# Sandwich transformer layer on eight cores: ScalarE rounds the GELU row in four strided passes, VectorE turns it block by block, and the last row tile is finished by halves

### Which function is being tuned?

```python
x = x + _layernorm(attn(_layernorm(x), Wqkv, bqkv, Wo, bo))
x = x + _layernorm(ffn(_layernorm(x), w1, b1, w2, b2))

def ffn(x, w1, b1, w2, b2):
    h = bitlinear(x, w1, b1)              # 1024 -> 4096
    h = jax.nn.gelu(h, approximate=False)
    return bitlinear(h, w2, b2)           # 4096 -> 1024

def bitlinear(x, w, b):                   # rows to 8 bits, weights to -1, 0, 1
    x = x * rsqrt(mean(x * x) + 1e-5)     # by row
    s = 127.0 / clip(max(abs(x)), 1e-5)   # by row
    xq = clip(round(x * s), -128, 127) / s
    return xq @ weight_quant(w).T + b
```

### Which lines change?

ScalarE now rounds the row, in four passes of 128x1024. Pass `j` takes every fourth run of 64 columns (16 runs), which are the columns that one block of the turn needs, so that VectorE turns in four instructions, each behind its pass. The squares are taken in two parts, columns 0 to 2047 after the GELU of block 4 and the rest after the last; their output goes to `gq` and no longer to `gsq`. VectorE works out the scale ahead of `y_add`; two of the turns stand ahead of the first column block of the next tile and two behind it. The last three passes that take off the rounding constant stand after blocks 5, 6 and 6 in place of 5, 6 and 7. SyncE issues the DMAs of a turned block as soon as it is turned. For the last tile half of these DMAs are issued by ScalarE, TensorE does columns 0 to 511 of the w2 product and then the rest, and VectorE and two queues bring the result out by halves. Left out below are the declarations of a tile with the constant 1536, of two columns of scalars and of the semaphores `gcR`, `fRh` and `oStZ`.

```diff
@@ -91,12 +92,12 @@
         mvf = [tile(ctx, "mvf%d" % i, [128, 2]) for i in range(2)]
         cy = [tile(ctx, "cy%d" % i, [128, 1]) for i in range(6)]
         k2 = [tile(ctx, "k2_%d" % i, [128, 1]) for i in range(6)]
-        two = tile(ctx, "two", [128, 14])
-        ry, rz, ra, rf, rg, ssg, k1 = ([two[:, 2 * n + i:2 * n + i + 1] for i in range(2)] for n in range(7))
+        two = tile(ctx, "two", [128, 18])
+        ry, rz, ra, rf, rg, ssg, k1, ssh, gca = ([two[:, 2 * n + i:2 * n + i + 1] for i in range(2)] for n in range(9))
         pts = tile(ctx, "pts", [128, 8])
         pt = [pts[:, i:i + 1] for i in range(8)]
         sv = tile(ctx, "sv", [128, 10])
-        cf, amx, mcl, rcl, cca, ccb, gmx, gcl, grc, gca = (sv[:, i:i + 1] for i in range(10))
+        cf, amx, mcl, rcl, cca, ccb, gmx, gcl, grc = (sv[:, i:i + 1] for i in range(9))
 
         with ExitStack() as actx:
             xs = [tile(actx, "xs%d" % i, [128, E]) for i in range(4)]
...
@@ -188,6 +189,10 @@
             if q < 32:
                 return w1scr[:, 512 * q:512 * q + 512]
             return w2scr[:, 512 * (q - 32):512 * (q - 32) + 512]
+
+        def rows_out(j):
+            r0 = 32 * (j // 4)
+            return dout.rearrange("(h r) e -> h r e", h=16)[4 * (j % 4):4 * (j % 4) + 4, r0:r0 + 32, :]
 
         def x_pair(T):
             return dx[128 * T:128 * T + 128, :].rearrange("(r c p) e -> p c r e", r=8, c=8)
...
@@ -274,22 +279,29 @@
                     load_o(it + 3)
                 q = it - 1
                 if 0 <= q < nt:
-                    sp.wait_ge(SM["gqT"], q + 1)
                     if q == 0:
                         sp.wait_ge(SM["oF"], 16 * nst)
                     if q >= 2:
                         sp.wait_ge(SM["fR"], q - 1)
-                    for j in range(4):
-                        for b in range(4):
+                    for b in range(4):
+                        sp.wait_ge(SM["gqT"], 4 * q + b + 1)
+                        for j in range(4 if q < nt - 1 else 2):
                             sp.dma_start(out=gT[q % 2][32 * b:32 * b + 32, 32 * j:32 * j + 32, :],
                                          in_=gsq[32 * j:32 * j + 32, 1024 * b:1024 * b + 1024]
                                          ).then_inc(SM["gL%d" % j], 16)
                 a = it - 3
-                if 0 <= a < nt:
+                if 0 <= a < nt - 1:
                     sp.wait_ge(SM["oR"], a + 1)
                     sp.dma_start(out=rows(dout, a), in_=fb[a % 2][:]).then_inc(SM["oSt%d" % (a % 2)], 16)
+            for half in range(2):
+                sp.wait_ge(SM["oR"], nt + half)
+                for h in range(2):
+                    sp.dma_start(out=rows(dout, nt - 1)[h, :, 512 * half:512 * half + 512],
+                                 in_=fb[(nt - 1) % 2][32 * h:32 * h + 32, 512 * half:512 * half + 512]
+                                 ).then_inc(SM["oStZ"], 16)
             sp.wait_ge(SM["oSt0"], 8 * nt)
-            sp.wait_ge(SM["oSt1"], 8 * nt)
+            sp.wait_ge(SM["oSt1"], 8 * nt - 16)
+            sp.wait_ge(SM["oStZ"], 128)
 
         def pool_prog(g):
             own = Own(g, SM["gO"])
...
@@ -354,8 +366,8 @@
                     own.wait()
                     g.tensor_tensor(ra[y % 2][:], pt[6][:], rz[y % 2][:], ALU.mult).then_inc(SM["pRz"], 1)
                 if 0 <= b < nt:
-                    g.wait_ge(SM["sQ"], b + 1)
-                    own.done(g.tensor_scalar(pt[7][:], ssg[b % 2][:], 1.0 / FF, EPS, ALU.mult, ALU.add))
+                    g.wait_ge(SM["sQ"], 2 * b + 2)
+                    own.done(g.tensor_scalar(pt[7][:], ssg[b % 2][:], ssh[b % 2][:], EPS, ALU.add, ALU.add))
                     own.wait()
                     g.tensor_tensor(rg[b % 2][:], pt[7][:], nh, ALU.pow).then_inc(SM["pRg"], 1)
...
@@ -514,6 +526,17 @@
                                 t.wait_ge(SM["oE"], nt)
                             if c >= 1:
                                 t.wait_ge(SM["fE"], c)
+                        if c == nt - 1:
+                            half = ch // 4
+                            for kt in range(8 * (ch % 4), 8 * (ch % 4) + 8):
+                                ins = t.matmul(pF[:, 512 * half:512 * half + 512], gT[c % 2][:, :, kt],
+                                               w2[:, kt, 512 * half:512 * half + 512],
+                                               start=(kt == 0), stop=(kt == 31))
+                            if ch == 3:
+                                ins.then_inc(SM["fRh"], 1)
+                            if ch == 7:
+                                ins.then_inc(SM["fR"], 1)
+                            continue
                         for kt in range(4 * ch, 4 * ch + 4):
                             for half in range(2):
                                 ins = t.matmul(pF[:, 512 * half:512 * half + 512], gT[c % 2][:, :, kt],
...
@@ -609,6 +632,22 @@
                 part = gT[q % 2][:, 32 * j:32 * j + 32, :]
                 s.activation(part, part.bitcast(F16), ACT.Identity, bias=mmag[:, 0:1]).then_inc(SM["gQ"], 1)
 
+            def square(b, lo, hi, acc):
+                s.wait_ge(SM["gE"], 8 * b + hi // 512)
+                if b >= 1:
+                    s.wait_ge(SM["gqT"], 4 * b)
+                s.activation(gq[:, lo:hi].bitcast(BF16), hb[:, lo:hi], ACT.Square, scale=1.0 / 64.0,
+                             accum_out=acc[:]).then_inc(SM["sQ"], 1)
+
+            def quant_g(b, j):
+                if j == 0:
+                    s.wait_ge(SM["sQ"], 2 * b + 2)
+                    s.wait_ge(SM["gcR"], b + 1)
+                src = hb[:].rearrange("p (k b f) -> p k b f", b=4, f=64)[:, :, j, :]
+                dst = gq[:].rearrange("p (k b f) -> p k b f", b=4, f=64)[:, :, j, :]
+                s.activation(dst, src, ACT.Identity, bias=pmag[:, 0:1],
+                             scale=gca[b % 2][:, 0:1]).then_inc(SM["gR"], 1)
+
             def abs_z(y):
                 s.wait_ge(SM["dZ"], y + 1)
                 s.activation(yb[:], zb[y % 5][:], ACT.Abs, bias=mvz[y % 2][:, 0:1],
...
@@ -667,16 +706,31 @@
                                      ACT.Gelu).then_inc(SM["gE"], 1)
                     if c == 3 and y < nt:
                         abs_z(y)
-                    if 0 <= q < nt and c >= 4:
+                    if c == 4 and 0 <= b < nt:
+                        square(b, 0, 2048, ssg[b % 2])
+                    if 0 <= q < nt and 4 <= c < 7:
                         center_g(q, c - 4)
+                    if 0 <= q < nt and c == 6:
+                        center_g(q, 3)
                 if y < nt:
                     evac_u(y)
                 if 0 <= b < nt:
-                    s.wait_ge(SM["gE"], 8 * b + 8)
+                    square(b, 2048, FF, ssh[b % 2])
                     for j in range(4):
-                        if b >= 1:
-                            s.wait_ge(SM["gL%d" % j], 64 * b)
-                    s.activation(gsq[:], hb[:], ACT.Square, accum_out=ssg[b % 2][:]).then_inc(SM["sQ"], 1)
+                        quant_g(b, j)
+                if b == nt - 1:
+                    for j in range(4):
+                        s.wait_ge(SM["gqT"], 4 * b + j + 1)
+                        for i in range(2, 4):
+                            s.dma_start(out=gT[b % 2][32 * j:32 * j + 32, 32 * i:32 * i + 32, :],
+                                        in_=gsq[32 * i:32 * i + 32, 1024 * j:1024 * j + 1024]
+                                        ).then_inc(SM["gL%d" % i], 16)
+            for half in range(2):
+                s.wait_ge(SM["oR"], nt + half)
+                for h in range(2, 4):
+                    s.dma_start(out=rows_out(nt - 1)[h, :, 512 * half:512 * half + 512],
+                                in_=fb[(nt - 1) % 2][32 * h:32 * h + 32, 512 * half:512 * half + 512]
+                                ).then_inc(SM["oStZ"], 16)
 
         def vector_prog(v):
             own = Own(v, SM["vO"])
...
@@ -767,6 +822,27 @@
                 own.wait()
                 v.bn_aggr(mvf[a % 2][:], bnf[:]).then_inc(SM["dF"], 1)
 
+            def f_last(a):
+                f, m, r = fb[a % 2], mvf[a % 2], rf[a % 2]
+                v.wait_ge(SM["oSt%d" % (a % 2)], 16 * (a // 2))
+                for half in range(2):
+                    v.wait_ge(SM["fRh" if half == 0 else "fR"], 1 if half == 0 else a + 1)
+                    cols = slice(512 * half, 512 * half + 512)
+                    own.done(v.scalar_tensor_tensor(f[:, cols], pF[:, cols], k2[a % 6][:, 0:1], b2b[:, cols],
+                                                    ALU.mult, ALU.add))
+                    own.wait()
+                    own.done(v.bn_stats(bnf[:, 6 * half:6 * half + 6], f[:, cols]))
+                own.wait()
+                v.bn_aggr(m[:], bnf[:]).then_inc(SM["dF"], 1)
+                v.wait_ge(SM["pRf"], a + 1)
+                own.done(v.scalar_tensor_tensor(cf[:], m[:, 0:1], r[:, 0:1], cy[a % 6][:], ALU.mult, ALU.add))
```

(54 more changed lines are left out.)

### What does the profiler show before the change?

How to read it: one execution, slowest core, us unless ns; L and a number is a source line. 1 busy time by engine, 2 the same in 40 slices (tenths; PEclk the granted TensorE clock), 3 DMA queues, 4 the chain that set the end, 5 groups by cost and what they waited for, 6 DMA issues and landing times.

```text
span 3042.2 us, 55373 instructions; the slowest of 8 cores (3026.7 to 3042.2 us)
## 1 busy us (share of the span) xinstructions
PE 2830.7 (93%) x18246; PEld 1500.1 (49%) x18434; DVE 2586.0 (85%) x4096; ACT 1639.1 (54%) x1942; POOL 514.8 (17%) x1088
## 2 busy tenths in 40 slices
PE   3999999999868999999999999999999999999996
PEld 1444444444434555555555555555555555555553
DVE  2688788888678999999999999999999899999984
ACT  2788798999764344344444444434434434434432
POOL 2111111111001111211211211211111111121110
PEclk9999999999979999999999999999999999999998
DMA  9798877777773222222222222222222222222212
GB/s 164 193 230 230 214 186 199 196 206 189 173 223 84 66 75 78 65 77 77 66 76 74 70 74 74 72 72 77 72 70 76 74 68 74 79 66 76 74 44 55
DMA packets 332380, 335.13 MB, mean 110 GB/s; under 512 B 231872, under 2 KB 246208, under 8 KB 329664
## 3 DMA queue, kind: packets, MB, share of 16 engines
q1 hardware_dynamic: 280720, 217.74, 27.0%
q10 hardware_dynamic: 27648, 75.51, 9.0%
q0 software_dynamic: 23728, 38.32, 5.9%
HBM read 197.21 MB, written 75.50 MB: 90 GB/s over the span
## 4 chain that ended last, share of the span: by engine, by line
DVE 47%; PE 27%; issue 16%; ACT 5%; DMA 2%; DVEq 2%; SPq 0%; POOL 0%; another core or an unknown queue 0%; ACTq 0%; POOLq 0%
PE pj L389 14%; DVE gsq L862 7%; PE pj L400 7%; DVE gm L838 5%; DVE hb L833 5%; DVE gq L855 5%; DVE sv L807 3%; DVE zb L795 2%; DVE fb L785 2%; DVE fb L762 2%; DVE yb L774 2%; PE pF L519 1%; DVE bnz L800 1%; ACT gT L610 1%; ACT hb L666 1%
## 5 line engine op out<-in xcount | busy, mean ns | idle before, releaser
L505 PE MATMUL pH<-w,uT 128*128 128x512 fp8e4 x4096 | 972.3, 381 | 73.7 <-DVE hb L833 64.5
L519 PE MATMUL pF<-w,gT 128*128 128x512 fp8e4 x4096 | 969.7, 380 | 12.4 <-ACT gT L610 10.4
L666 ACT ACTIVATE hb<-hb 128x512 f32<-128x512 f32 x512 | 320.1, 625 | 1159.2 <-DVE hb L833 1159.2
L519 PEld LDWEIGHTS pF<-w,gT 128*128 128x128 bf16 x4096 | 586.8, 143 | 337.6 <-issue 19.7
L505 PEld LDWEIGHTS pH<-w,uT 128*128 128x128 bf16 x4096 | 392.8, 98 | 570.4 <-issue 134.2
L389 PE MATMUL pj<-tT,wq 128*128 128x512 bf16 x1929 | 463.1, 384 | 26.8 <-issue 13.1
L833 DVE SCALAR_TENSOR_TENSOR hb<-pH,two,b1b 128x512 f32<-128x512 f32 x512 | 379.4, 741 | 21.9 <-PE pH L505 14.7
L838 DVE TENSOR_REDUCE gm<-hb 128x1 f32<-128x512 f32 x512 | 346.3, 676 | 35.0 <-ACT hb L666 34.7
L389 PEld LDWEIGHTS pj<-tT,wq 128*128 128x128 bf16 x2048 | 189.6, 99 | 226.2 <-issue 24.1
L610 ACT ACTIVATE gT<-gT,mmag 128x1024 bf16<-128x1024 f16 x256 | 290.3, 1134 | 17.0 <-DMA gT<-gsq 17.0
L400 PE MATMUL pj<-wq,tT 128*128 128x512 bf16 x1019 | 235.9, 384 | 11.9 <-DMA wq<-wqT 7.6
(11 more groups left out here) (97 smaller groups left out, 2899.7 us busy)
## 6 DMA issues: line engine op xcount, KB each, us to landing
gT<-gsq SPq DMA_DIRECT2D x1024, 64.0 KB, 2.0
wst<-w1T ACTq DMA_DIRECT2D x64, 512.0 KB, 6.6
wst<-w2T ACTq DMA_DIRECT2D x64, 512.0 KB, 6.6
xb<-x SPq DMA_DIRECT2D x64, 512.0 KB
out<-fb SPq DMA_DIRECT2D x64, 512.0 KB
xs<-x POOLq DMA_DIRECT2D x112, 256.0 KB, 7.0
vscr<-vn SPq DMA_DIRECT2D x128, 128.0 KB, 6.7
vh<-vscr SPq DMA_DIRECT2D x128, 128.0 KB, 7.1
```

The source lines that it names most:

```text
L505: ins = t.matmul(pH[:, n % 3, :], uT[b % 2][:, et, :], w1[:, et, 512 * ch:512 * ch + 512], start=(et == 0), stop=(et == 7))
L519: ins = t.matmul(pF[:, 512 * half:512 * half + 512], gT[c % 2][:, :, kt], w2[:, kt, 512 * half:512 * half + 512], start=(kt == 0), stop=(k ...
L666: s.activation(hb[:, 512 * c:512 * c + 512], hb[:, 512 * c:512 * c + 512], ACT.Gelu).then_inc(SM["gE"], 1)
```

### How long did it take before?

| | before |
|---|---|
| three runs | 3102.87 us median (3044.84 to 3112.92) |
| the profiled execution | 3043.79 us, span of its slowest core 3042.2 us |
| PE, DVE, ACT busy over the span | 93%, 85%, 54% |
| window 1500 to 2500 us: PE, DVE, ACT busy | 969.2, 909.8, 444.7 us |
| window 2960 to 3043 us: PE, DVE, ACT busy | 52.5, 37.4, 17.4 us |
| rounding of the row on VectorE (L855) | 2353 ns, once a tile |
| turning of the row on VectorE (L862) | 3722 ns, once a tile |
| chain that ended last | VectorE 47%, TensorE 27%, issue 16%, ScalarE 5% |

### Faster or slower?

The kernel now needs 3.0% less time.

| | before | after |
|---|---|---|
| seven runs of each | 3102.16 us median, lowest 3038.88 | 2949.37 us median, lowest 2945.39 |
| ratio of the times | | 0.9704, 95% interval 0.9676 to 0.9733 |
| span of the profiled execution | 3042.2 us | 2947.8 us |
| period of a tile in the second stage | 32.8 us | 31.6 us |
| from the start of the last w1 product to the end | 64.2 us | 46.4 us |

In some executions of either kernel one half of the chip ran slower; the ratio leaves them out, and the medians do not. By the ratio the change is faster by 3.0%. The spans differ by 94.4 us: the last w1 product starts at 2977.98 us before and at 2901.40 us after (76.6 us), and what follows it is 17.8 us shorter. The period is taken from the distance of the transposes in front of proj_y, over 49 tiles before (1608.08 us) and 51 after (1609.57 us).

The account below looks back on a forecast made before the run. TensorE was taken as all but full, held up by VectorE's order; 3044 - 48 (steady tiles) - 11 (end) = 2985 us, forecast as 2987 us, range 2965 to 3052.

Parts of the forecast that it names:

- TensorE's wait for VectorE: Second stage: TensorE waits for column blocks VectorE brings out of PSUM, 0.95 us a tile, 61 us over 64 tiles.
- the forecast of 48: Steady tiles of the second stage: TensorE's wait falls from 0.95 to about 0.2 us, 0.75 x 64 = 48 us.
- The next tile's blocks: Second and third column blocks of the next tile come 0.6 to 0.9 us earlier, leaving TensorE about 0.2 us wait.
- The parts: Per tile: last GELU about 1 us later, last square about 1.8, GpSimd wait about 1, four passes about 4.5, turn pieces about 1 each.
- ScalarE was to take the rounding: Second stage: the 2.35 us rounding moves from VectorE to ScalarE, busy 44%, as four passes of about 4.5 us.
- the chain of square, power, scale and ScalarE's passes: Strongest opposite case: next tile's blocks wait; 2 us late means TensorE waits about 2 us a tile, 3100 us; slower 0.08.
- The end: After the steady tiles: 11 us saved, from earlier transfers on two queues and the row leaving by halves.
- The first w2 product of the last tile: At the end, sixteen transfers start with the first block turned and share two queues: about 6 us off.
- VectorE's work behind the matmuls: At the end, the row leaving by halves saves some 2 us of VectorE work.
- the matmuls themselves: Last tile's matmuls of 16.94 us stay as they are.
- the store: Leaving by halves saves about 3 of the 10 us from VectorE's last instruction to the end.

Follow-up runs that it names:

- the old ending: Changed kernel with the last tile multiplied, normed and stored as in the kernel before, its transfers and store all by SyncE's queue: ratio 0.9738.

### Why was the prediction right in direction and too small in size?

The prediction was 2987 us, a gain of 57 us over the 3044 us of the profiled execution, of which 48 in the steady tiles and 11 at the end (their sum gives 2985). A gain of more than 2% was given a chance of 0.4, and no change beyond 2% one of 0.52. The changed kernel took 2949.37 us in the median and was 3.0% faster by the ratio. The spans differ by 94.4 us, 76.6 in the steady tiles and 17.8 at the end. The time fell below the forecast range of 2965 to 3052 us.

**Main cause.** TensorE is the engine that sets the period of a tile, 31.5 us when nothing stops it. Before the change something did: the path from the last GELU of a tile, through the square (ScalarE), the power (GpSimd), the scale (VectorE), rounding and turn, to the moment when VectorE has brought the first three column blocks of the next tile out of PSUM. TensorE has three buffers and cannot start the sixth w1 product before that. From the end of the last GELU to the third block the path took 21.8 us before and 19.5 us after (means over 54 tiles). The last GELU itself came 0.9 us later, so the third block left 1.4 us sooner, 1.1 us in the tiles shown here. That is just enough: TensorE's wait fell from 1.28 us a tile to 0.03 us, and the period from 32.8 to 31.6 us; 64 tiles make 77 to 80 us of it.

Before the change two branches ended together ahead of the scale, in the tile at 2000 us at 2004.74 us (power) and 2004.80 us (VectorE's own row work, `y_add` in it):

```profile
2004.19 0.55 POOL L360 TENSOR_TENSOR two<-pts,nhalf 128x1 f32<-128x1 f32 x1
...
2004.66 0.14 DVE L843 TENSOR_REDUCE sv<-gm 128x1 f32<-128x8 f32 x1
...
2004.97 0.21 DVE L846 TENSOR_SCALAR sv<-sv,two 128x1 f32<-128x1 f32 x1 [0.17 <-DVE sv L843]
```

Over 54 tiles they ended 0.05 us apart on the mean. So a shorter square alone would have met VectorE's branch (read from these rows, not run), and the changed kernel with the square put back into one pass, the scale still ahead of `y_add`, gained nothing (ratio 1.0029). By these rows the two steps need each other.

The wait can be computed from the timelines. Take the transposes in front of proj_y (pG) as the zero of TensorE's clock in a tile. Undisturbed, the sixth w1 product starts 21.17 us later, and a block frees its buffer some 0.14 us after VectorE's instruction ends. What is over is the wait:

| kernel | third block out, us after pG | wait | 31.53 + wait | distance of two tiles in the timeline |
|---|---|---|---|---|
| before | 22.25 | 1.22 | 32.75 | 32.76 |
| changed | 21.15 | 0.12 | 31.65 | 31.65 |
| changed, squares in one pass | 22.52 | 1.49 | 33.02 | 33.02 |
| changed, ScalarE rounds in one pass | 22.05 | 1.02 | 32.55 | 32.55 |
| changed, VectorE rounds | 23.67 | 2.64 | 34.17 | 34.18 |

The table is read from single tiles near 2000 us; the means over the stage are up to 0.2 us off them. Over 54 tiles the sixth w1 product starts 22.45 us after pG before and 21.20 us after, so the waits are 1.28 and 0.03 us, and 31.53 + wait gives the mean periods of 32.81 and 31.56 us.

**TensorE's wait for VectorE was put at 0.95 us a tile, 61 us in all, as the most that any change on VectorE could give back: the step that failed.** The number was the idle time in front of the matmuls, 54.4 us in 57 tiles. But a group of eight matmuls is shown as 1.89 us long, while in an undisturbed stream the next group starts 1.73 us after it. The idle time is counted only from the modelled end, so each stop hides 0.16 us. The two stops of a tile before:

```profile
2013.56 1.89 PE L519 MATMUL pF<-w,gT 128*128 128x512 fp8e4 x8
...
2015.78 1.89 PE L505 MATMUL pH<-w,uT 128*128 128x512 fp8e4 x8 [0.33 <-DVE hb L833]
...
2017.51 1.89 PE L519 MATMUL pF<-w,gT 128*128 128x512 fp8e4 x8
...
2019.98 1.89 PE L505 MATMUL pH<-w,uT 128*128 128x512 fp8e4 x8 [0.59 <-DVE hb L833]
```

Measured from start to start, they were 0.49 and 0.74 us, 1.23 us together, where the idle column had 0.33 and 0.59. The ceiling was 79 us, and not 61. Of the 28.6 us by which the steady tiles beat the forecast of 48, this explains some 18, and the 0.2 us of wait that did not stay some 11. The Trainium skill, page "Perfetto Trace Analysis", section "Identifying the Most-Contended Engine", warns that the busy time of matmuls is a poor measure of how close a kernel is to the limit, since they are pipelined. By that rule the 0.92 us of idle time should not have been used as the distance to the limit, and the traces agree: 0.92 shown, 1.23 given back. The page's reason, that pipelined instructions look smaller in a trace, does not fit this profile: here a group is shown as 1.89 us long, and the next follows after 1.73 us.

**The next tile's blocks were to leave PSUM 0.6 to 0.9 us earlier, with 0.2 us of wait left: right mechanism, too careful.** The third block left 1.1 us earlier in the tiles of the table and 1.4 us on the mean (22.31 to 20.91 us after pG), and 0.03 us of wait stayed on the mean, 0.26 us at most. The parts were near: last GELU 0.9 us later (forecast 1), square 1.90 us (forecast 1.8), power waited for 0.45 us (1), four ScalarE passes 4.65 us (4.5), two turns 1.96 us (2).

**ScalarE was to take the rounding, since it had room and VectorE's order held TensorE: right, and the order is what counts, not VectorE's load.** With an unused pass of 1.2 us added on VectorE where it waits for the last GELU, the kernel took no longer (ratio to the kernel before 0.9692 against 0.9704). With the same pass ahead of the first turn the period rose by 0.75 us and the time to 2998 us, of which some 5 us are a longer store at the end. The load of VectorE does not count; its place on the path does.

**Should the chain of square, power, scale and ScalarE's passes end later than placed, TensorE would wait: right, and the danger was real.** With the squares put back into one pass, the scale came 1.6 us later and the kernel ran at 1.0029 of the kernel before. With the rounding done by ScalarE in one pass of 3.81 us, sooner done than four of 4.65 us, the first turn waited 1.34 us for it and the ratio was 0.9932. With the rounding given back to VectorE and all else kept, it took 3100 us. Undoing one part costs 1.1 us a tile (rounding in one pass), 1.6 us (squares in one pass) or 2.4 us (rounding on VectorE), where the whole change brought 1.26 us: all three lie on the same path, and the path of the changed kernel leaves next to nothing to spare, so each delay is paid nearly in full. The single parts were never run on top of the kernel before, and the new order of the scale was never undone alone, so what that order is worth by itself is not measured.

**The end was to be 11 us shorter: it was 17.8 us.** The first w2 product of the last tile came 8.35 us sooner (forecast 6; 4.9 us of it also with the old ending, by squares, rounding and turn in parts), VectorE's work behind the matmuls fell by 0.74 us (2), and the matmuls themselves by 1.25 us (0), since more of them ran at the higher clock: the granted clock was 0.50 of full speed, which is 1.2 GHz, from 3007 to 3014 us before, where TensorE had been idle for 10.4 us ahead of them, and 0.66 on the mean of 2923 to 2928 us after, where it had been idle for 2.0 us. The term that was missed is the store: from the last VectorE instruction to the end it took 10.35 us before and 2.87 us after, 7.5 us and not 3. The forecast let the row leave by halves, with less to write at the end. But 160 GB/s over 2.87 us are some 459 KB of the tile's 524 KB, for the first half is ready only 1.3 us before the second. What changed is the rate, from 51 to 160 GB/s, and with it the share of busy DMA engines, from 0.18 to 0.55. With each half stored by one DMA that covers all 128 rows it took 7.80 us, at 66 GB/s and 0.22, so two halves stored this way give 2.55 us. The Trainium skill, page "DMA: Bandwidth & Descriptors", section "Why a DMA increments its semaphore by 16 and not by 1", says that such a DMA runs on the largest number of engines, 16 at most, that divides the slowest dimension of both its sides. The output side of the whole store is 4 x 32 x 1024, so by that rule it uses 4 of 16 engines, and each of the cut ones (32 rows) 16. The traces agree: the share in the middle of the uncut stores is 0.24 to 0.25. The number of engines is not all, though: at that share one DMA of the whole tile moved 51 GB/s and two of half a tile 85 GB/s, and why is open. The second queue changed at the same time, and its part was not measured apart.

### What carries over to other kernels?

When one engine is nearly full and a fixed order ties the others to it, find the path that ends in its stop and count only what lies on it: 1.2 us of work off the path cost nothing here, and on it 0.75 us. Where two branches end together on such a path, as the power and VectorE's row work did here, shorten both. Measure stops of TensorE from start to start against an undisturbed stretch, and not by the idle column. A pass that is cheaper in sum can be dearer on the path: the first part of a split one is what the next engine waits for.

### What did the hardware show that I had not expected?

- ScalarE's pass over 16 runs of 64 columns costs little more than over a plain stretch: four of 128x1024 took 4.65 us, one of 128x4096 took 3.81 us, 0.28 us for each pass more. How much of that is the stride and how much any further instruction costs was not run apart.
- While VectorE rounds the row from float32 to float16, GpSimd hardly moves: its instruction of 128x1, 0.22 us elsewhere, took 2.17 us beside a rounding of 2.33 us in the run in which VectorE rounds, and ended with it. With the rounding on ScalarE, GpSimd's busy time over the span fell from 514.8 to 421.4 us. The held-up instruction was on no path that mattered.
- A store of 512 KB by one DMA moved 51 GB/s with nothing else under way, and the same tile cut into eight DMAs on two queues at 160 GB/s in the last 2.87 us.
